# Spectral convolution: the channels of two steps in three pieces of 128 rows, the first layer regrouped, its bias in the ReLU

### What is the reference?

```python
xf = jnp.fft.rfft2(x, axes=(1, 2), norm='ortho').reshape(B, H, W // 2 + 1, nb, bs)
xs = jnp.stack([xf.real, xf.imag], axis=-1)
o1 = jax.nn.relu(compl_mul_add_act(xs, w1, b1))      # real: a.re w.re - a.im w.im + c.re; imag: the cross terms + c.im
o2 = softshrink(compl_mul_add_act(o1, w2, b2), 0.01)
out = jnp.fft.irfft2(o2[..., 0] + 1j * o2[..., 1], s=(H, W), axes=(1, 2), norm='ortho') + x
```

### What does the change do?

The spectrum lines of two steps (2 x 2 x 96 = 384 columns of `sin`) are cut in three pieces of 128 rather than four of 96. The even step transforms pieces 0 and 1, the odd step piece 2. In layer 1 each step then has one whole piece of 128 rows and a rest of 64 rows; the rest's low part is put in the other 64 partitions, beside its high part, with the weight rows doubled. Layer 1 becomes ten products of 256 columns. The real part's sign goes in the weights, the bias to the activation, which becomes two. The weights are loaded and split for each group. `sin` is loaded by parity, in runs of 96 elements where they were 192; the steps at the edge of a group load pieces and zeros.

```diff
-                for e in range(2):
-                    for t, (tile, matrix) in enumerate(plan):
-                        bank = h_bank[b][0:BLOCK, t * SIDE + e * HALF:t * SIDE + (e + 1) * HALF]
-                        mm = nc.tensor.matmul(bank, sin[:, slot, b, tile, e], fh[:, e, matrix],
-                                              start=True, stop=True)
+                for chunk in ((2,) if b else (0, 1)):
+                    for e in range(2):
+                        columns = sin[:, slot, e].rearrange("p b t c -> p (b t c)")[:, chunk * 128:(chunk + 1) * 128]
+                        to = chunk * SIDE + e * HALF
+                        mm = nc.tensor.matmul(h_chunks[:, to:to + HALF], columns, fh[:, e], start=True, stop=True)
...
-                for p, (data, part, bias) in enumerate(((spec_hi, 0, 1), (spec_hi, 1, 1), (spec_lo, 0, 0))):
-                    rows = BLOCK + bias
-                    if p < 2:
-                        nc.tensor.matmul(both, m1[0:BLOCK, part, blk, 0], data[0:BLOCK, s], start=p == 0, stop=False)
-
-                    nc.tensor.matmul(both[:, 0:SIDE], m1[0:rows, part, blk, 1], data[0:rows, s, 1],
-                                     start=False, stop=False)
-                    nc.tensor.matmul(both[:, SIDE:], m1[0:rows, part, blk, 2], data[0:rows, s, 0],
-                                     start=False, stop=False)
-                nc.tensor.matmul(both, m1[0:BLOCK, 0, blk, 0], spec_lo[0:BLOCK, s], start=False, stop=True) \
-                    .then_inc(l1_mm, 1)
+                whole_hi, rest, whole_lo = spec_hi[:, s, s], spec_hi[:, s, 1 - s], spec_lo[:, s]
+                for t in range(2):
+                    to = l1_bank[0:BLOCK, t * SIDE:(t + 1) * SIDE]
+                    (w_hi, w_lo), (r_hi, r_lo) = ([m1[:, blk % 2, s, kind, part, t] for part in range(2)]
+                                                  for kind in (WHOLE, REST))
+                    nc.tensor.matmul(to, w_hi, whole_hi, start=True, stop=False)
+                    nc.tensor.matmul(to, w_lo, whole_hi, start=False, stop=False)
+                    nc.tensor.matmul(to, r_hi, rest, start=False, stop=False)
+                    nc.tensor.matmul(to, r_lo, rest, start=False, stop=False)
+                    mm = nc.tensor.matmul(to, w_hi, whole_lo, start=False, stop=True)
+                mm.then_inc(l1_mm, 1)
...
-                    nc.scalar.activation(spec_hi[0:BLOCK, n % 2].rearrange("p t y -> p (t y)"),
-                                         h_bank[b][0:BLOCK, :], ACT.Copy).then_inc(spec_hi_done, 1)
+                    nc.scalar.activation(spec_hi[:, b].rearrange("p c y -> p (c y)"),
+                                         h_chunks[:, b * SIDE:(b + 2) * SIDE], ACT.Copy).then_inc(spec_hi_done, 1)
...
-                    nc.scalar.activation(hid[0:BLOCK, (n - 1) % 2].rearrange("p t y -> p (t y)"),
-                                         l1_bank[0:BLOCK, :], ACT.Relu).then_inc(hid_done, 1)
+                    for t in range(2):
+                        last = nc.scalar.activation(hid[0:BLOCK, (n - 1) % 2, t],
+                                                    l1_bank[0:BLOCK, t * SIDE:(t + 1) * SIDE],
+                                                    ACT.Relu, bias=bias1[:, blk, t:t + 1])
...
-                    nc.vector.tensor_tensor(spec_lo[:, n % 2].rearrange("p t y -> p (t y)"), h_bank[b][0:BLOCK, :],
-                                            spec_hi[0:BLOCK, n % 2].rearrange("p t y -> p (t y)").bitcast(F32),
+                    nc.vector.tensor_tensor(spec_lo[:, b], h_chunks[:, 2 * b * SIDE:(2 * b + 1) * SIDE],
+                                            spec_hi[:, b, b].bitcast(F32), ALU.subtract)
+
+                    own, other = slice(64 * b, 64 * b + 64), slice(64 - 64 * b, 128 - 64 * b)
+                    nc.vector.tensor_tensor(spec_hi[other, b, 1 - b], h_chunks[own, SIDE:2 * SIDE],
+                                            spec_hi[own, b, 1 - b].bitcast(F32),
                                             ALU.subtract).then_inc(spec_lo_done, 1)
...
-                    sp.dma_start(sin[:, slot, b].rearrange("p t e c -> p t (e c)"),
-                                 slab(s1, g, 0 if q < 2 else u.count(2, b - 1 - KX * g))) \
-                        .then_inc(sin_in[slot], DMA)
+                if paired(u.first):
+                    g = place(2 * u.first)[0]
+                    for e in range(2):
+                        sp.dma_start(sin[:, slot, e].rearrange("p b t c -> p (b t) c"),
+                                     lines(g, u.count(4, -2 - 2 * KX * g), 4, e)).then_inc(sin_in[slot], DMA)
+                    return
...
+                for b, kind in of:
+                    nc.vector.tensor_scalar(m1[:, g % 2, b, kind, 0, 0], m1_raw[:, b, kind, 0],
+                                            sign[:, b, kind:kind + 1], None, ALU.mult)
+                nc.vector.tensor_copy(to_im[:, :, :, 0], raw_im).then_inc(w1_hi_done, 1)
```

More of the change, by code:

```diff
@@ L78 @@
 SIN_SLOTS = 8
+WEIGHTS_FROM, WEIGHTS_AT = 3, 55
+WHOLE, REST = 0, 1
 class Index:
@@ L151, in edges, with special, paired, sin_edges @@
     return 3 * DMA * sum(place(n)[1] < 2 and n // 2 % 2 == slot for n in range(min(2 * last + 2, STEPS)))
+def special(n):
+    return place(n)[1] < 2
+def paired(u):
+    return not special(2 * u) and not special(2 * u + 1) and place(2 * u)[0] == place(2 * u + 1)[0]
+def sin_edges(slot, last):
+    total = 0
+    for u in range(min(last + 1, UNITS)):
+        if u % 2 == slot and not paired(u):
+            total += sum(8 if special(2 * u + b) else 2 for b in range(2)) - 2
+    return total * DMA
+def weights_due(at):
+    g = place(2 * at.first)[0]
+    return g + 1 if g < GROUPS - 1 and at.reg is None and at.first == first_unit(g) + WEIGHTS_AT else 0
 def walk_w(engine, unit, first, start, end, last):
@@ L162, in walk_w, with spectral_conv @@
         unit(Index(k))
-def spectral_conv(nc, x, w1, b1, w2, b2, fwd_w, inv_w, fwd_h, inv_h, out):
+def spectral_conv(nc, x, w1, b1, w2, b2, fwd_w, inv_w, fwd_h, inv_h, signs, blank, out):
     s1 = nc.dram_tensor("s1_scratch", (GROUPS, HALF, 2, PITCH), F32, kind="Internal").ap()
@@ L196, in spectral_conv @@
         sin = sb("sin", [128, SIN_SLOTS, 2, 2, 2, GC])
-        spec_hi = sb("spec_hi", [BLOCK + 1, 2, 2, SIDE], F32R)
-        spec_lo = sb("spec_lo", [BLOCK, 2, 2, SIDE], F32R)
+        spec_hi = sb("spec_hi", [128, 2, 2, SIDE], F32R)
+        spec_lo = sb("spec_lo", [128, 2, SIDE], F32R)
         hid = sb("hid", [BLOCK + 1, 2, 2, SIDE])
@@ L209, in spectral_conv @@
         iw_parts = sb("iw_parts", [128, 2, 2, 2, 128], F32R)
-        fh = sb("fh", [128, 2, 3, 128])
+        fh = sb("fh", [128, 2, 128])
         ih = sb("ih", [128, 2, 2, 128], F32R)
-        m1 = sb("m1", [BLOCK + 1, 2, NBLOCKS, 3, BLOCK], F32R)
+        m1_raw = sb("m1_raw", [128, 2, 2, 2, BLOCK])
+        m1 = sb("m1", [128, 2, 2, 2, 2, 2, BLOCK], F32R)
+        bias1 = sb("bias1", [BLOCK, NBLOCKS, 2])
+        sign = sb("sign", [128, 2, 2])
         m2 = sb("m2", [BLOCK + 1, NBLOCKS, 3, BLOCK])
@@ L215, in spectral_conv @@
         share = sb("share", [128, 1])
-        h_bank = [ps("h_bank0"), ps("h_bank1")]
+        h_chunks = ctx.enter_context(nc.psum_tensor("h_chunks", [128, 1024], F32))
+        h_bank = [h_chunks[:, 0:512], h_chunks[:, 512:1024]]
         l1_bank, l2_bank = ps("l1_bank"), ps("l2_bank")
@@ L223, in spectral_conv @@
         prepared = sem("prepared")
+        w1_in, w1_hi_done, w1_ready = sem("w1_in"), sem("w1_hi_done"), sem("w1_ready")
         x_edge, y_edge = sem("x_edge"), sem("y_edge")
@@ L236, in spectral_conv @@
         sin_in = [sem("sin_in%d" % i) for i in range(SIN_SLOTS)]
+        sin_edge = [sem("sin_edge0"), sem("sin_edge1")]
         h_mm, l1_mm, l2_mm = sem("h_mm"), sem("l1_mm"), sem("l2_mm")
@@ L261, in slab, with lines @@
             return scratch[g, q][:, 0:HALF * SLAB_ROW].rearrange("t (h c) -> h t c", h=HALF)
+        def lines(g, first, count, e):
+            rows = s1[g].rearrange("q t c -> (q t) c")[bass.ds(first, count), 0:HALF * SLAB_ROW]
+            return rows.rearrange("n (h e c) -> h e n c", h=HALF, e=2)[:, e]
         def slots_of(scratch, g, row):
@@ L358, in load_sin, with load_w1 @@
                             sp.wait_ge(s1_put[s], 2 * DMA * GUNITS // 2 * (g + 1))
-                    sp.dma_start(sin[:, slot, b].rearrange("p t e c -> p t (e c)"),
-                                 slab(s1, g, 0 if q < 2 else u.count(2, b - 1 - KX * g))) \
-                        .then_inc(sin_in[slot], DMA)
+                if paired(u.first):
[4 more added lines that the diff above has]
+                    return
+                for b in range(2):
+                    g, q = place(2 * u.first + b)
+                    for e in range(2):
+                        landed = sin_edge[u.slot] if b else sin_in[slot]
+                        if q >= 2:
```

(128 more changed lines are left out.)

### What did one profiled run look like?

How to read it: one execution, slowest core, us unless ns; L and a number is a source line. 1 busy time by engine, 2 the same in 40 slices (tenths; PEclk the granted TensorE clock), 3 DMA queues, 4 the chain that set the end, 5 groups by cost and what they waited for, 6 DMA issues and landing times.

```text
span 5827.8 us, 114234 instructions
## 1 busy us (share of the span) xinstructions
PE 5692.6 (98%) x33586; PEld 4955.0 (85%) x33586; DVE 4196.2 (72%) x6652; ACT 3115.8 (53%) x5913; POOL 3246.1 (56%) x2632
## 2 busy tenths in 40 slices
PE   8999999999999999999999999999999999999975
PEld 4799998888888888888888888888888888999942
DVE  7777767777777777777777777777777776788865
ACT  3566655555555555555555555555555555566621
POOL 4444446666666666666666666666666664222245
PEclk9999999999999999999999999999999999999987
DMA  9755557777777777777777777777777776555577
GB/s 269 231 173 173 169 170 219 220 215 216 216 217 215 227 214 213 225 219 213 222 214 216 216 227 214 214 224 217 213 221 207 224 219 195 170 168 166 170 203 211
DMA packets 1922372, 1215.86 MB, mean 209 GB/s; under 512 B 1131570, under 2 KB 1921570, under 8 KB 1922084
## 3 DMA queue, kind: packets, MB, share of 16 engines
q1 hardware_dynamic: 1850244, 1185.62, 68.6%
q10 hardware_dynamic: 71840, 26.75, 1.7%
HBM read 608.06 MB, written 603.98 MB: 208 GB/s over the span
## 4 chain that ended last, share of the span: by engine, by line
PE 95%; issue 2%; POOL 1%; DVE 1%; DVEq 0%; POOLq 0%; DMA 0%; SPq 0%; ACT 0%; ACTq 0%
PE h_bank L462 15%; PE l_bank L497 12%; PE l_bank L496 12%; PE fwd_bank L541 9%; PE inv_bank L567 9%; PE l_bank L477 8%; PE l_bank L479 6%; PE l_bank L481 6%; PE ih_even L509 5%; PE ih_odd L509 5%; PE l_bank L483 4%; PE h_bank L534 1%; PE inv_bank L571 1%; PE fwd_bank L538 1%; PE fwd_bank L534 1%
## 5 line engine op out<-in xcount | busy, mean ns | idle before, releaser
L744 POOL TENSOR_TENSOR pf<-hf 128x384 f32<-128x384 f32 x856 | 870.7, 1048 | 1304.6 <-DVE wmov L807 1304.6
L653 ACT ACTIVATE above<-l_bank,minus2l 128x384 f32<-128x384 f32 x1032 | 599.8, 581 | 1035.2 <-PE l_bank L497 1035.2
L858 DVE SCALAR_TENSOR_TENSOR shrunk<-l_bank,above 128x384 f32<-128x384 f32 x1032 | 573.4, 556 | 802.3 <-ACT above L653 802.0
L462 PE MATMUL h_bank<-fh,sin 128*96 128x128 f32 x8256 | 1069.8, 272 | 2.7 <-DMA sin<-s_scratch 2.7
L462 PEld LDWEIGHTS h_bank<-fh,sin 128*96 128x96 f32 x8256 | 1010.1, 162 | 4.0 <-issue 3.3
L496 PE MATMUL l_bank<-m,hid 97*128 97x192 f32 x4128 | 1009.3, 325 | 0.3 <-DVE shrunk L858 0.3
L497 PE MATMUL l_bank<-m,hid 96*128 96x192 f32 x4128 | 1007.9, 325 | 0.0
L961 POOL TENSOR_TENSOR vp<-vw 128x768 f32<-128x768 f32 x232 | 434.6, 1873 | 994.1 <-DVE vw L883 994.1
L496 PEld LDWEIGHTS l_bank<-m,hid 97*128 97x128 f32 x4128 | 752.5, 190 | 208.0 <-issue 0.6
L864 DVE TENSOR_TENSOR spec_lo<-h_bank,spec_hi 96x512 fp32r<-96x512 f32 x1032 | 708.5, 687 | 301.2 <-ACT spec_hi L660 297.8
L718 POOL TENSOR_TENSOR hf<-xt 128x384 f32<-128x384 f32 x476 | 827.7, 1739 | 149.8 <-DVE wmov L744 94.5
(11 more groups left out here) (109 smaller groups left out, 9436.0 us busy)
## 6 DMA issues: line engine op xcount, KB each, us to landing
sin<-s_scratch SPq DMA_DIRECT2D x1032, 192.0 KB, 3.5
s_scratch<-wout SPq DMA_DIRECT2D x512, 384.0 KB, 3.4
vmov<-s_scratch SPq DMA_DIRECT2D x512, 384.0 KB, 3.9
s_scratch<-sout SPq DMA_DIRECT2D x1016, 192.0 KB, 2.8
xt<-in_x SPq DMA_DIRECT2D x1008, 192.0 KB, 3.2
out_dram<-yt SPq DMA_DIRECT2D x874, 192.0 KB, 4.2
out_dram<-yt ACTq DMA_DIRECT2D x134, 192.0 KB, 2.4
xt<-in_x SPq DMA_DIRECT2D x32, 96.0 KB, 3.0
```

The source lines that it names most:

```text
L462: mm = nc.tensor.matmul(bank, sin[:, slot, b, tile, e], fh[:, e, matrix], start=True, stop=True)
L744: last = vec.tensor_tensor(to[:, form, :, :, e].rearrange("p v r c -> p r v c"), hf[:, 0, e], hf[:, 1, e, ::-1], alu)
```

### How fast was the old version?

| what | value |
|---|---|
| profiled execution, its own time / span | 5829.62 us / 5827.8 us |
| TensorE (PE) busy | 5692.6 us (98%), granted clock 0.988 on the mean |
| VectorE / ScalarE / GpSimd busy | 72% / 53% / 56% |
| chain that ended last, by engine | PE 95%, issue 2%, POOL 1%, DVE 1% |
| window 2500 to 3200 us: PE, DVE, ACT, POOL busy | 700.00, 502.51, 377.68, 444.97 us; clock 1.00, DMA share 0.73, 216 GB/s |
| window 500 to 1000 us | DMA share 0.62, 183 GB/s |
| window 5500 to 5828 us | DMA share 0.72, 203 GB/s |
| one step, from a first L462 to the next, in the timeline | 3005.58 to 3010.98, 5.40 us |
| L864 spec_lo, 512 columns / L858 shrunk, 384 columns (DVE) | 687 ns / 556 ns |
| L675 hid, 512 columns / L620 wout, 384 columns (ACT) | 594 ns / 491 ns |
| longest idle of PE before one line | 12.9 us before L567 |

### What happened to the run time?

New time over old: 0.9309, so faster.

The changed kernel took 5429.1 us (median of 4 runs, 5428.12 to 5429.8) against 5832.14 us before: a ratio of 0.9309, 95% interval 0.9293 to 0.9325, 403 us less. The profiled execution took 5429.32 us and spans 5427.5 us.

A forecast was written before the change was run, and what follows sets the result against it. TensorE was taken to bound the kernel: layer 1's 0.21 and the H transform's 0.18 make 0.39 us less in each of 1032 steps, 402 us, giving 5430 us; predicted 5435 us, 8 times in 10 between 5395 and 5510.

The forecast's parts named there:

- Layer 1 gets ten products of 256 columns: In layer 1, ten products of 256 columns take 1.20 us a step where 1.41 us was reckoned before, 0.21 less.
- The H transform saves 0.18 us a step: In the H transform, eight passes a step (0.87 us) become six on the mean (0.69 us), 0.18 us less.
- a charge for weights 128 columns wide: In the H transform, a short pass with 128-wide weights costs about 0.115 us, against 0.109 us before.
- What is added stays beside the path: Added VectorE, ScalarE and DMA work does not delay TensorE; loads at the group edges may cost a few us.
- VectorE at 80% of a step, ScalarE at 62%: Busy shares of a 5.0 us step after the change; VectorE gains 0.16 us a step from 256-column operations.
- DMA share at 0.82 and no wait on it: Sin in shorter runs and the shorter step raise the DMA share to about 0.82, beside the path.
- the strongest way to the other side: Shorter runs double sin load time, the one queue falls behind, TensorE waits 0.5 us a step: near 5950 us.

### Why the prediction held, and which of its steps did not

The time forecast was 5435 us (5395 to 5510), the time measured 5429.1. **The main cause of the 403 us is that TensorE, which never rested in the middle of the kernel, has fewer columns to stream.** Put back alone in the changed kernel, the four passes that the odd step's H transform lost cost 212.7 us, and the 512 columns a step that layer 1 lost cost 227.4 us. Outside the first group TensorE had no room to hide them.

*Layer 1 gets ten products of 256 columns and saves 0.21 us a step (217 us).* Right: with the columns put back the kernel took 227.4 us more, 0.22 a step, and by the starts layer 1 went from 1.49 to 1.26 us.

*The H transform saves 0.18 us a step, with a charge for weights 128 columns wide.* The saving was under-sized: 212.7 us with the passes put back, 0.21 a step. The price of layer 1 was put together from single products and the rest given to the transform, 0.87 us for eight passes; by the starts they took 0.79, and layer 1 took 1.49 rather than 1.41, as its first product, right behind the transform, is followed after 0.32 us and the later one of its kind after 0.23. The charge was too high as well. It came from a forward tile cut in passes of 96 and 288 columns, while the same eight passes take 0.79 us with the narrower weight and 0.81 with the wider: 0.02 us for eight, where 0.05 was charged (0.115 against 0.109 us a pass).

*What is added stays beside the path, apart from a few us at the group edges.* This step failed, in two places. The prediction looked for losses in the loads at the edges and did not price the new split of the weights in the middle of each group. VectorE does ten operations in a row for it, in seven groups: 7.6 us in three of them, 2.6 to 4.1 us in the others. The softshrink's second half stands behind them, and in the three TensorE stops for 4.7 us and comes back at a lower clock (0.76 in the 10 us with the wait, 0.95 in the next 20). With the split left out the kernel took 5402.3 us, 26.8 less. The second place is the first group: its steps shrank from 4.627 to 4.351 us, 0.28, while those of the last group shrank by 0.44. VectorE is busy nine tenths of the time there, and layer 2 waits for its softshrink 27 times, up to 0.3 us each; with either removed part put back they are all but gone. At 0.15 us for each of 129 steps this is an estimated 20 us. The trace shows it, but no run took work from VectorE there.

So the time came out close to the forecast partly by luck, as two errors went opposite ways: the work removed was worth 0.435 us a step by the starts, 449 us and not 402, and 46 came back, of which 26.8 are the split and about 20 the first group.

*VectorE at 80% of a step, ScalarE at 62%.* In the window from 2500 to 3200 us VectorE was busy 602.47 of 700 us, 86%. The price of the two operations for the low part was right: 417 and 422 ns, against an estimate of 0.42 us, and 0.15 us more a step. What was missed is an untouched operation, the one that writes `yt`. Its groups, before and after:

```profile
L895 DVE TENSOR_TENSOR yt<-vp 128x768 f32<-128x768 f32 x480 | 444.1, 965 | 49.8 <-POOL vp L963 47.1 <-DMA out_dram<-yt 2.7
```

```profile
L972 DVE TENSOR_TENSOR yt<-vp 128x768 f32<-128x768 f32 x480 | 719.9, 1539 | 51.0 <-POOL vp L1042 47.0 <-DMA out_dram<-yt 3.9
```

It grew from 965 to 1539 ns, 276 us in all or 0.27 a step. In the rows below it runs beside an operation of GpSimd in both kernels, but it is not the same one of the two that gets longer. Before:

```profile
3018.90 2.95 POOL L718 TENSOR_TENSOR hf<-xt 128x384 f32<-128x384 f32 x1
3019.16 1.82 DVE L895 TENSOR_TENSOR yt<-vp 128x768 f32<-128x768 f32 x2
```

After:

```profile
3000.90 3.42 DVE L972 TENSOR_TENSOR yt<-vp 128x768 f32<-128x768 f32 x2
3001.79 1.72 POOL L790 TENSOR_TENSOR hf<-xt 128x384 f32<-128x384 f32 x1
```

The shorter step is not the reason: with the transform's passes put back, so that a step takes 5.2 us, the median is 1747 ns as against 1748 in the changed kernel and 948 before. What sets which of the two is held up stays open. ScalarE was right in sum (425.07 of 700 us, 61%), though the ReLU with its bias takes 458 ns and not 390:

```profile
L744 ACT ACTIVATE hid<-l_bank,bias 96x256 f32<-96x256 f32 x2064 | 845.1, 458 | 41.2 <-PE l_bank L548 36.1
```

Without a bias, in the kernel before with its ReLU done in halves, the same 256 columns took 376 ns, so the bias costs 82. The Trainium skill ("ScalarE: Activation LUTs", What ACT_TABLE_LOAD costs) says that a bias read from a column of SBUF adds about 93 ns to an activation; the trace agrees within 11 ns. Doing both operations in halves in the kernel before left it at 5831.09 us against 5831.51, so this added work was rightly put beside the path.

*DMA share at 0.82 and no wait on it; the strongest way to the other side was that loads of `sin` in runs half as long make the one DMA queue fall behind.* The share is 0.81 in the window from 2500 to 3200 us, and TensorE waits there for VectorE alone. With the short runs alone in the kernel before, the share rose from 0.73 to 0.76 and the time was 5831.1 us against 5831.8: that way falls.

### What carries over to other kernels?

Where one engine never waits, reckon what a change takes from it by the distance between starts of like instructions, and confirm by putting each removed part back alone. Read the border between two kinds of work from the row where the second starts, not as a remainder: here the remainder gave the transform 0.87 us where the rows give 0.79. A part put back shows too little wherever another engine has come to set the pace, so compare stretch by stretch (0.09 us a step in the first group against 0.22 later). Then list every new operation on the helpers, the rare ones too: what an engine does once a group, ten operations in a row, is next to nothing in its busy share (0.04 us a step on the mean) and still stops the chain if work that the bound engine needs is queued behind it. Spread such work over the steps, or put it behind the operation that is waited for; that remedy was not tried here.

### What did the runs show of the hardware?

A VectorE operation from SBUF to SBUF can take three to four times as long while GpSimd works. The split's signed copies of 128x96 (L870) took 263 ns at best and 1026 ns as the median beside GpSimd's folds of about 1.0 us; its subtractions (L875), near 1960 us and near 2610 us (duration ns, min/median/max):

```profile
L875 DVE SCALAR_TENSOR_TENSOR m<-m_raw,sign,m x4: 313/316/319, 1962.7 to 1963.3; 128x96 fp32r<-128x96 f32 x4
```

```profile
L875 DVE SCALAR_TENSOR_TENSOR m<-m_raw,sign,m x4: 928/1042/1043, 2610.6 to 2613.4; 128x96 fp32r<-128x96 f32 x4
```

The first four ran while GpSimd had no operation in work, the second beside four of its folds; the group near 1960 us made TensorE wait not at all. The length of VectorE's operation became that of GpSimd's. The Trainium skill ("SBUF — State Buffer", SBUF: two separate sides) explains such a case: VectorE and GpSimd share a pair of ports, and a VectorE operation with two SBUF inputs (against a GpSimd operation that reads SBUF), or in a mode with two ports, and a GpSimd operation shut each other out for a whole instruction. The durations agree with it, and so does `yt`, which has two SBUF inputs; no run moved GpSimd's work away to prove it.

A wait of 4.7 us of TensorE cost about 8 us: the granted clock was 0.76 in the 10 us that hold it and 0.95 in the 20 us behind it, where it is 1.00 without the wait; from 2618 to 2622 us it is 0.50, the lower of its two levels (1.2 GHz). With three such waits and the one of 1.6 us that makes 25.6 of the 26.8 us that leaving the split out gave back, of which 15.7 are idle time. A wait of 0.23 us costs more than itself too, at a granted clock of 1.00: in the rows near 512 us the forward product's start and layer 2's lie 0.56 us apart, where they lie 0.17 apart without a wait.

Work put on VectorE's other half of the partitions had no price of its own: the subtraction that reads 64 partitions and writes the other 64 took 422 ns, the one of 128 partitions beside it 417.
